# A reordered pipeline step, and a weight folding moved from a block of its own into the first two steps

### What is the reference?

```python
x = x + _L0_xattn_ref(_layernorm(x), ctx_1024, ctx_1024, ...)     # first attention
x = x + _L0_attn_ref(_layernorm(x), W_KQV, W_O)                   # causal self attention
x = x + _L0_ffn_ref(_layernorm(x), router_w, w1, w2)              # 8 experts, the best 2 mixed
x = x + _L1_xattn_ref(ctx_1024, _layernorm(x), ln1_w, ln1_b, ln2_w, ln2_b, Wq, Wkv, Wo)
...
# inside _L1_xattn_ref, 16 heads of 64:
q = latn @ Wq
k, v = jnp.split(kv_input @ Wkv, 2, axis=-1)
weight = softmax((q * scale) @ (k * scale).T)
return (weight @ v) @ Wo
```

### Which lines change?

Loading: the second attention's weights are fetched during the first attention, into one buffer that `xn`, `xn_t` and `q_raw` of the first attention use before. The block `fold_resampler_weights` is dropped. Its turns and products are done in the first two steps of the rest of the first layer, in the banks of `h_ps`, with copies shared out between ScalarE and VectorE. Within a step, the projection of tile t+1 and its addition, statistics and root are done at the end of step t, and the later two of the four query parts move from between the weighted values and the experts' second product (in `s_ps`) to behind the projection (in `h_ps`).

```diff
@@ cross_attention_0
-        xn = sb("xn", [P, TOK_TILES, D])
-        xn_t = sb("xn_t", [P, TOKENS])
+        xn = g.fold_raw[:, 0:TOK_TILES, :]
+        xn_t = g.fold_raw[:, TOK_TILES:2 * TOK_TILES, :].rearrange("p n k -> p (n k)")
...
                 if b == 1:
                     load_rest_0(sp, g, dram, rest_loaded)
+                    sp.wait_ge(q_split, 2 * GROUPS)
+                    load_fold_weights(sp, g, dram, rest_loaded)
...
+def load_fold_weights(sp, g, dram, loaded):
+
+    sp.dma_start(g.fold_raw[:, 0:PAIRS, :], dram.L1_xattn_Wq.rearrange("d (n k) -> d n k", k=P)).then_inc(loaded, 16)
+    for i in range(2):
+        blocks = slice(i * PAIRS, i * PAIRS + PAIRS)
+        sp.dma_start(g.fold_raw[:, PAIRS:3 * PAIRS, :][:, blocks, :],
+                     dram.L1_xattn_Wkv.rearrange("d (n k) -> d n k", k=P)[:, blocks, :]).then_inc(loaded, 16)
+    sp.dma_start(g.fold_raw[:, 3 * PAIRS:4 * PAIRS, :], dram.L1_xattn_Wo.rearrange("(n k) d -> k n d", k=P)).then_inc(loaded, 16)
-def fold_resampler_weights(nc, g, dram):
...
@@ rest_of_layer_0, gpsimd
+            root(0, 0)
+            nc.gpsimd.tensor_tensor(g.x_tok[:, 1:TOK_TILES, :], g.x_tok[:, 1:TOK_TILES, :],
+                                    bo[:].unsqueeze(1).broadcast_to([P, TOK_TILES - 1, D]), ALU.add).then_inc(biased, 1)
             for t in range(LAST + 1):
                 a, b, c, e = tiles_at(t)
                 if a is not None:
-                    root(0, a)
-                    if a == 0:
-                        nc.gpsimd.tensor_tensor(g.x_tok[:, 1:TOK_TILES, :], g.x_tok[:, 1:TOK_TILES, :],
-                                                bo[:].unsqueeze(1).broadcast_to([P, TOK_TILES - 1, D]), ALU.add).then_inc(biased, 1)
...
+                if t + 1 < TOK_TILES:
+                    root(0, t + 1)
@@ rest_of_layer_0, tensor
+            def turn_weights(i):
+                if i >= 2:
+                    pe.wait_ge(f_copied[i % 2], i // 2)
+                for n in range(4):
+                    last = turn(h_ps[:, i % 2, P * n:P * n + P], g.fold_raw[:, 4 * i + n, :])
+                last.then_inc(f_turned, 1)
+
+            def fold(i):
+                if i < 2:
+                    for k in range(2):
+                        pe.wait_ge(f_copied[k], GROUPS // 2)
+                else:
+                    pe.wait_ge(f_taken[i % 2], i // 2)
+                half = slice(64 * (i % 2), 64 * (i % 2) + 64)
+                for n in range(2):
+
+                    m = 2 * (i // 2) + n
+                    nc.tensor.matmul(h_ps[:, i % 2, P * n:P * n + P], fold_t[half, m, :], fold_t[half, PAIRS + m, :], start=True, stop=True)
+                    last = nc.tensor.matmul(h_ps[:, i % 2, 2 * P + P * n:3 * P + P * n], fold_t[half, 2 * PAIRS + m, :],
+                                            g.fold_raw[half, TURNED + m, :], start=True, stop=True)
+                last.then_inc(f_made, 1)
+
+            project(0)
+            turn_weights(0)
+            turn_weights(1)
             for t in range(LAST + 1):
                 a, b, c, e = tiles_at(t)
-                if a is not None:
-                    if a:
-                        pe.wait_ge(v_bd_done, a)
-                    for i in range(2 * QUADS):
...
+                if t == 1:
+                    fold(2)
+                    fold(3)
+                if c == 0:
+                    for k in range(2):
+                        pe.wait_ge(f_taken[k], HEADS // 4)
                 if c is not None:
                     pe.wait_ge(xb_copied, c + 1)
                     if c:
                         pe.wait_ge(mixed, EXPERTS * c)
+                    if e:
+                        pe.wait_ge(q_copied, 4 * e)
...
                     turn(xa_ps, xa[:]).then_inc(xa_turned, 1)
+                if t == 0:
+                    turn_weights(2)
+                    turn_weights(3)
+                if t == 1:
+                    fold(4)
+                    fold(5)
...
                     mm.then_inc(v_done, 1)
+                if t == 0:
+                    turn_weights(4)
+                    turn_weights(5)
...
                     mm.then_inc(weighed, 1)
-                if e is not None:
-                    for part in range(2):
-                        if b is not None:
-                            pe.wait_ge(p_copied, 2 * b + part + 1)
-                        else:
-                            pe.wait_ge(q_copied, 4 * (e - 1) + 3 + part)
-                        queries(e, 2 + part, s_ps[:, part])
...
                     mm.then_inc(attended, 1)
+                if t + 1 < TOK_TILES:
+                    project(t + 1)
+                if t == 0:
+                    fold(0)
+                    fold(1)
+                if t == 1:
+                    fold(6)
+                    fold(7)
+                if e is not None:
+                    for part in range(2):
+                        if c is not None:
+                            pe.wait_ge(mixed, EXPERTS * c + HALF * part + HALF)
+                        else:
+                            pe.wait_ge(q_copied, 4 * e + part + 1)
+                        queries(e, 2 + part, h_ps[:, part])
+                if b is not None:
                     pe.wait_ge(xb_done, b + 1)
@@ rest_of_layer_0, scalar
+            take_turned(0)
             for t in range(LAST + 1):
...
                     copy(xa_t[:], xa_ps, xa_copied)
+                if t == 0:
+                    take_turned(2)
+                    take_turned(4)
+                    take_fold(0)
+                    take_fold(2)
+                if t == 1:
+                    take_fold(4)
...
-                if e is not None:
-                    for part in range(2):
-                        take_queries(e, 2 + part, s_ps[:, part])
...
                     copy(attn_t[:].rearrange("p r m q -> p m r q"), attn_ps.rearrange("p (m r q) -> p m r q", m=2, r=2), attn_copied)
+                if t == 1:
+                    take_fold(6)
+                if e is not None:
+                    for part in range(2):
+                        take_queries(e, 2 + part, h_ps[:, part])
+                if b is not None:
                     sc_e.wait_ge(xb_turned, b + 1)
@@ rest_of_layer_0, vector
+            add_input(0)
+            input_statistics(0)
+            take_turned(1)
             for t in range(LAST + 1):
...
-                if a is not None:
-                    dve.wait_ge(projected, a + 1)
-                    dve.wait_ge(biased, min(a + 1, 2))
-                    tt(x1[a % 2][:], x1_ps, g.x_tok[:, a, :], ALU.add).then_inc(x1_done, 1)
-                    dve.wait_ge(x1_done, a + 1)
-                    statistics(0, a, x1[a % 2][:], 1.0, LN_EPS)
...
                     normalise(0, a, xa[:], x1[a % 2][:], xa_done)
+                if t == 0:
+                    take_turned(3)
+                if t == 1:
+                    take_fold(3)
...
+                    if t == 0:
+                        take_turned(5)
+                    if t == 1:
+                        take_fold(5)
                     dve.wait_ge(kq_done, a + 1)
...
+                if t + 1 < TOK_TILES:
+                    add_input(t + 1)
                 if b is not None:
                     if b:
                         dve.wait_ge(xb_turned, b)
                     normalise(1, b, xb[:], x2[b % 2][:], xb_done)
+                if t + 1 < TOK_TILES:
+                    input_statistics(t + 1)
+                if t == 0:
+                    take_fold(1)
+                if t == 1:
+                    take_fold(7)
```

More of the change, by code:

```diff
@@ L527, in cross_attention_0 @@
         block_of = sb("block_of", [ONES_AT, QUAD])
-        q_raw = [sb(f"q_raw{i}", [ONES_AT, BANK]) for i in range(2)]
+        q_raw = [g.fold_raw[0:ONES_AT, 16 + 4 * i:20 + 4 * i, :].rearrange("p n k -> p (n k)") for i in range(2)]
         q_st = sb("q_st", [ONES_AT, GROUPS, TOKENS])
@@ L948 @@
 EXPERTS, FF_BLOCKS = 8, 4
-LOADS_0, LOADS_1 = 16 * 7, 16 * 11
+LOADS_0, LOADS_1 = 16 * 11, 16 * 11
 WIDTH = 4
@@ L1168, in rest_of_layer_0 @@
         xc, lat_w = sb("xc", [P, D]), sb("lat_w", [P, D])
+        fold_t = sb("fold_t", [P, 3 * PAIRS, P])
         lat, lat_t = two("lat", [P, D]), sb("lat_t", [P, P])
@@ L1204, in rest_of_layer_0 @@
         block = ctx.enter_context(nc.Block())
+        TURNED = 3 * PAIRS
+        GROUPS = TURNED // 4
+        f_turned, f_made = sem("f_turned"), sem("f_made")
+        f_copied, f_taken = ([sem(f"{what}{i}") for i in range(2)] for what in ("f_copied", "f_taken"))
         def tiles_at(t):
@@ L1283, in _, with project @@
             last.then_inc(w_turned, 1)
+            def project(a):
+                if a:
+                    pe.wait_ge(v_bd_done, a)
+                for i in range(2 * QUADS):
+                    u, part = divmod(i, 2)
+                    mm = nc.tensor.matmul(x1_ps, g.act_t[:, u, part, P * a:P * a + P], g.wo_half[:, u, part],
```

(37 more changed lines are left out.)

### What does the profiler show before the change?

One profiled execution on the slowest core, in us unless ns is written; L12 is line 12 of the kernel. 1 busy time (PEld: TensorE's weight loads), 2 busy tenths in 40 slices (PEclk: granted clock), 3 DMA queues, 4 the chain that ended last, 5 costly groups with the idle time before them and its releaser, 6 DMA issues. The chain is left out here.

```text
span 2001.5 us, 33395 instructions
## 1 busy us (share of the span) xinstructions
PE 1738.1 (87%) x11692; PEld 1227.9 (61%) x11692; DVE 1240.1 (62%) x3068; ACT 854.5 (43%) x1931; POOL 521.2 (26%) x707
## 2 busy tenths in 40 slices
PE   5799999999977898279999999999999999999423
PEld 2466666666655787256676766667666676675322
DVE  5466666666643665466666666666666666654477
ACT  2255565655541333144444444444444444443222
POOL 1001000000001221234334543245433354310123
PEclk9699999999997898689999999999999999999665
DMA  4335344444410011210000000000000000000000
GB/s 108 95 86 114 95 106 102 112 100 101 92 51 0 22 62 45 92 52 11 28 18 28 27 16 22 17 27 27 27 11 17 27 27 27 1 1 1 0 5 5
DMA packets 32659, 90.35 MB, mean 45 GB/s; under 512 B 8552, under 2 KB 17424, under 8 KB 32528
## 3 DMA queue, kind: packets, MB, share of 16 engines
q1 hardware_dynamic: 32528, 88.71, 16.5%
HBM read 40.43 MB, written 8.91 MB: 25 GB/s over the span
## 5 line engine op out<-in xcount | busy, mean ns | idle before, releaser
L2016 PE MATMUL c_pv_ps<-c_prob_t,c_xn 128*128 128x512 f32 (+2 forms) x896 | 411.7, 596 | 0.0
L340 ACT ACTIVATE c_prob<-c_score_ps,c_neg_max 128x512 f32<-128x512 f32 (+1 forms) x512 | 304.3, 607 | 64.6 <-PE c_scratch L2002 35.0
L871 DVE TENSOR_REDUCE a_chunk_max<-a_side_ps 128x1 f32<-128x512 f32 (+1 forms) x416 | 260.8, 665 | 109.3 <-PE a_side_ps L692 109.1
L359 DVE TENSOR_REDUCE c_chunk_max<-c_score_ps 128x1 f32<-128x512 f32 (+1 forms) x512 | 291.0, 581 | 47.2 <-PE c_score_ps L266 45.6
L237 PE MATMUL c_turn_ps<-consts,c_prob 128*128 128x128 f32 (+2 forms) x1792 | 286.2, 277 | 12.1 <-DVE c_prob_t L369 11.3
L237 PEld LDWEIGHTS c_turn_ps<-consts,c_prob 128*128 128x128 f32 (+2 forms) x1792 | 212.3, 139 | 98.1 <-issue 32.4
L2016 PEld LDWEIGHTS c_pv_ps<-c_prob_t,c_xn 128*128 128x128 f32 (+2 forms) x896 | 157.8, 190 | 163.5 <-issue 163.4
L373 DVE COPY c_prob_t<-c_turn_ps 65x128 f32<-65x128 f32 (+1 forms) x256 | 61.5, 280 | 298.0 <-PE c_turn_ps L237 298.0
L804 ACT ACTIVATE a_prob<-a_st_ps 128x1024 f32<-128x1024 f32 (+1 forms) x224 | 214.4, 958 | 66.8 <-PE a_st_ps L676 66.8
L266 PE MATMUL c_score_ps<-c_x_hi,c_q_hi 128*128 128x512 f32 (+1 forms) x512 | 218.5, 427 | 2.4 <-ACT c_prob L340 1.6
L324 ACT ACTIVATE c_prob_t<-c_turn_ps 128x512 f32<-128x512 f32 x128 | 76.4, 597 | 277.5 <-PE c_turn_ps L237 276.1
(11 more groups left out here) (288 smaller groups left out, 2640.9 us busy)
## 6 DMA issues: line engine op xcount, KB each, us to landing
a_stack<-a_k_hi SPq DMA_DIRECT2D x128, 200.1 KB, 4.1
a_stack<-a_k_lo SPq DMA_DIRECT2D x64, 200.1 KB, 4.2
a_ctx<-in_ctx_dram SPq DMA_DIRECT2D x16, 768.0 KB
c_ctx<-in_ctx_dram SPq DMA_DIRECT2D x16, 768.0 KB
absorbed_queries<-b_q_out SPq DMA_DIRECT2D x16, 512.0 KB, 3.6
c_q_raw<-absorbed_queries SPq DMA_DIRECT2D x16, 512.0 KB, 3.3
w<-in_L_ffn_w_dram SPq DMA_DIRECT2D x2, 512.0 KB
f_raw<-in_L_xattn_Wkv_dram SPq DMA_DIRECT2D x2, 512.0 KB, 5.1
```

The source lines that it names most:

```text
L340: nc.scalar.activation(prob[s % 2][:, cols], score_ps[:, cols], ACT.Exp, bias=neg_max[:, s % 2:s % 2 + 1], accum_out=sums[:, (s // QUAD) % ...
L359: nc.vector.reduce_max(chunk_max[:, s % 2, c:c + 1], score_ps[:, quad_chunk(c, keys)], AX_X).then_inc(chunk_max_done, 1)
L871: nc.vector.reduce_max(out, rows, AX_X).then_inc(side_taken, 1)
L2016: last = nc.tensor.matmul(lay.own.pv_ps[:], t.xn[m][0:rows, i, :], lay.own.prob_t[u][0:rows, i, :], start=(i == 0), stop=(i == LAT))
```

### How fast was the old version?

| what | value |
|---|---|
| time, median of 3 runs | 2008.15 us (1999.8 to 2008.78) |
| profiled execution: time | 2003.31 us |
| profiled execution: span | 2001.5 us |
| TensorE busy (PE) | 1738.1 us, 87% |
| VectorE busy (DVE) | 1240.1 us, 62% |
| ScalarE busy (ACT) | 854.5 us, 43% |
| GpSimd busy (POOL) | 521.2 us, 26% |
| mean granted TensorE clock | 0.928 of full speed |

### Faster or slower?

Run time went down by 2.4%.

The changed kernel takes 1956.86 us (1952.83 to 1957.63), against 2004.88 us for the kernel before in the same comparison. The ratio is 0.9756, with a 95% interval of 0.9729 to 0.9782: 48.0 us less. The forecast was 1984 us, 1974 to 1994.

A forecast was written before the change was run, and what follows sets the result against it. Between the attentions the kernel was taken as bound by a serial stretch, then by TensorE and the waits inside a step. 23 - 8 + 8 - 1 = 22 us less, plus perhaps 2 us, gave 1984 us, range 1974 to 1994.

The forecast's parts named there:

- the step: In each of 7 steps between the attentions: a gain of about 1.2 us, 8 us together.
- the wait for the second normalisation: In a step TensorE waits about 2.5 us, 19.8 us over 8 steps; projection and later queries were to cover it.
- The new wait ahead of the router: In a step, ScalarE takes the last queries before copying the turned rows: 0.8 to 1.3 us of new wait.
- The folding: In steps 0 and 1: about 14.5 us of folding stays, part hides in waits, 8 us come back on the path.
- The 2 us of clock: Start of the rest: perhaps 2 us gained from TensorE not standing idle for 10 us before this part.
- The serial stretch: Between first attention and the rest: loading earlier and folding inside steps removes about 23 us, about 1 us being left.
- The last step: Last step before the second attention: its queries share two banks now, giving at most 1 us back.

### Why was the prediction wrong?

The direction was right; the gain was 48.0 us where the terms of the forecast summed to 22 to 24 us. The forecast counted from 2008.15 us, and the same kernel measured 2004.88 in the comparison; of the 27 us by which the changed kernel came in under 1984, 24 are gain that was missed. About 20 of them lie in the rest of the first layer, the pipeline between the two attentions: there the terms of the forecast left about 1 us net (8 of the steps and 2 of clock, less 8 of folding and 1 of the last step), and it fell by 21.2 us, from 207.09 to 185.93 us.

- **The main cause: the step.** The forecast was a gain of about 1.2 us in each of 7 steps, 8 us together. Its mechanism is there: the projection and the later queries cover the wait for the second normalisation. The term was mis-sized. A full step fell from 20.55 to 17.25 us, 3.3 us, and with the new order alone, the folding left in its own block, the rest of the first layer fell by 20.7 us and the kernel from 2005.2 to 1982.2 us.
- **What was missing in that term: the clock.** The forecast charged the wait with its own length. Behind each wait of 2.37 us TensorE was granted 0.55 of full speed for 2.71 us, and the projection took 1.92 us instead of 1.16. With the old order kept and the wait merely filled with idle products, the step fell to 19.03 us and the kernel to 1994.3 us. So 1.5 of the 3.3 us are clock; the other 1.8 are the wait itself, 2.37 us gone and 0.58 us new. The duration that the forecast took for the projection, 1.9 us, came from this slow stretch, and the granted clock there was not part of its sum.
- **The new wait ahead of the router** was forecast at 0.8 to 1.3 us; it was 0.58 us.
- **The folding** is the second step that failed: it was to bring 8 us back on the path. With loading and folding moved and the old order kept, the rest of the first layer took 204.13 us against 207.09 without any folding in it, and the kernel 1973.5 us. The folding's products stood in waits of the first two steps, where the granted clock rose from 0.64 to 0.84 and from 0.74 to 0.90. That the faster products around them paid for them fits these rows; how much each wait gave was not measured.
- **The 2 us of clock** were forecast in one place, at the start of the rest, because TensorE would no longer stand idle for 10 us ahead of it. They do not show there: the first 5 us of the rest were granted 0.50 in the changed kernel, and 0.68 before.
- **The serial stretch**, the loads and the folding's own block between the first attention and the rest, was sized well: 23 us forecast, 23.1 measured (24.48 to 1.40 us).
- **The last step** was to give back up to 1 us. From its first query product to the second attention's first load it took 12.40 us, and 12.37 before: next to nothing.

The two halves do not add up: the order alone shortens the rest by 20.7 us, the folding alone by 3.0, both together by 21.2. Most of the overlap is in one stretch, from the first softmax reciprocal to the second. It took 20.07 us before, at a granted clock of 0.74; 17.74 us with the folding alone, 17.39 with the new order alone and 17.94 with both, each of the three at 0.90. So each half alone takes 2.3 to 2.7 us off it, and both together 2.1.

### What carries over to other kernels?

A recurring wait of TensorE is to be charged with its length and with the clock behind it: read the granted clock of the stretch after the wait, and the duration of a product there beside the same product elsewhere. Work moved into such waits can be free, so the price of added products in waiting steps is not their busy time. Filling the wait with idle products is a cheap test of how much of it is clock, and was here worth 0.6% by itself. Such a test is read from the stretch that it changes: a block that the edit did not touch took 3.3 us longer in that run.

### What did the runs show of the hardware?

In the kernel before a wait of 2.37 us, in a step of 20.55 us with TensorE busy for 18.13 us, was followed by a granted clock of 0.55, and the projection behind it took the same 1.92 us in all six steps in which one stood behind that wait. A wait of 1.3 us, put into the changed kernel, was followed by a lower clock in the first two steps and not in the third, at equal waits and equal work; the wait of 0.58 us left the clock at 1.00. The folding block of the kernel before was granted 0.89, and 0.59 in the kernel with idle products added further on, though the block and the wait ahead of it (10.28 and 10.18 us) were all but the same; its 88 product instructions kept TensorE busy for 12.15 and 15.98 us. So the length of the wait alone did not decide it, and which wait costs clock has to be read from the trace of the kernel at hand.
